# An expert loop in pairs of steps: down products two steps behind, all turns of a pair at its head, one identity residual less

## Chip, core and metric

One core of a Trainium2 chip (eight cores, two dies; the other seven are idle). The metric is the device time of one execution in microseconds; smaller is better. The kernel before takes 209.64 us in the median of three runs (209.48 to 209.82).

## What is computed

One transformer block on 16 sequences of 64 tokens, width 512, all in float32:

```python
x = x + attention(layernorm(x), ctx)           # one head, keys and values from ctx
h = layernorm(x)
gu = h @ shared_w_gate_up.T                    # shared expert, inner width 512
shared = silu(gu[:, :512]) * gu[:, 512:] @ shared_w_down.T
probs = softmax(h @ gate_w.T)                  # 16 experts
vals, idx = top_k(probs, 2); vals = vals / vals.sum()
for each token and each of its two experts e:  # expert's inner width 128
    gu = h @ w_gate_up[e].T                    # 512 -> 2 x 128
    out_e = silu(gu[:128]) * gu[128:] @ w_down[e].T
x = x + shared + sum(vals * out_e)
```

There are 1024 tokens, so 2048 pairs of a token and an expert. The change touches only the loop over the experts and the last sums.

## The kernel before, in words

**Up to the loop.** Attention, the layer norm, the router and the gate and up products of the shared expert take the first 110 us. The pairs of token and expert are sorted by expert into quarters of 32 rows, each quarter of one expert alone, and four quarters make one step of 128 rows. There are NS = 20 steps. All expert weights lie in SBUF by then (`moe_gu`, `moe_dn`).

**One step s** is worked on by all engines:

- GpSimd gathers 128 token rows from DRAM into `grow[s % 4]` (`gather`, L424) and later scatters the 128 result rows (`scatter`, L433). Its queue is written as gather(s), then scatter(s - BEHIND), with BEHIND = NG + 3 = 7.
- TensorE turns the gathered rows, four transposes of 128 x 128, into bank 4, 5, 2 or 3 (`turn`, L721). VectorE copies them to `gT[s % 4]` (`tokens_out`, L1258).
- TensorE multiplies them with the gate and up weights of four experts, quarter by quarter, into bank s % 2 (`gate_up`, L732). A product on a quarter is 32 columns of the array wide, and four of them, one for each quarter, run side by side. Quarter 0 reads `moe_gu` at an address in a register (the number of its expert). The other three read copies in `guW`, of which VectorE makes two (`copy_gu`, L1264) and ScalarE the third (`copy_gu`, L931). There are two sets of `guW`, so a copy for step s + 2 waits until gate_up(s) is done (`gu_done`).
- ScalarE takes the silu of the gate half (in its `step`, L961), VectorE multiplies it with the up half into `hh` (`mul_h`, L1240).
- TensorE turns `hh`: in even-numbered heads as one transpose (`turn_h_whole`, L747), elsewhere as four matrix products with the identity, 32 columns wide (`turn_h`, L752). Both write into columns 256 to 383 of bank s % 2. VectorE copies the result to `hT[s % 2]` (`out_h`, L1235).
- TensorE multiplies with the down weights (`down`, L759) into bank 6 + s % 2. It waits for `hT_out`, `dn1_out`, `dn23_out` and `y_out`. Its weights of quarters 1 to 3 are copies in `dnW`, of which there is **one set**: VectorE makes one (`copy_dn`, L1273), ScalarE two (`copy_dn`, L938, counted by `dn23_out`). Each copy waits until the down product before is done (`y_done`).
- ScalarE copies the result to `ys` (`out_y`, L944), from where it is scattered.

**The order on each engine** is written out by hand. TensorE (`step`, L769) runs gate_up(s) and then down(s - 1): the down product is one step behind. At the head of each even step it turns the rows of two coming steps. An odd step has its `turn_h` between the two halves of gate_up. ScalarE's `step` (L958) is silu(s), copy of `guW` for s + 2, two copies of `dnW` for s, out_y(s - 1). Before step s, `experts_of` (L271) loads four expert numbers into registers on each engine that needs them.

**After the loop** the shared expert's down product runs in eight tiles of 128 tokens (`shared_down`, L621), mixed at first with turn_h and down of the last step. VectorE sums: `combine(t)` (L1315) adds two scattered rows, each times its weight (two instructions, L1324), `add_shared(t)` (L1072) adds the product in PSUM (L1075). For a tile in RESIDUAL = (5, 6), L282, TensorE itself adds the residual `xs` with an identity product (L633), and combine reads the bank, so that add_shared falls away. SyncE loads the scattered rows back in eight DMAs (L342) and stores each finished tile (L345). Nearly all matrix products are issued at L452 (`mm`), so groups are told apart by the names of their tiles.

Of the kernel before, what the change touches and what calls it, by code (L numbers as in the profile page):

```python
# [14 lines left out]
P = 128  # L15


def xattn_moe(nc, x, ctx_t, ctx_n, wq, wk, bqk, gate_t, moe_gu_t, moe_dn_t, sh_gu_t, sh_dn_t, out):
# [4 lines left out]
    _, NT, D = x.shape  # L23
    T = NT * P
    C = D // P
# [19 lines left out]
    with ExitStack() as ctx:  # L45
# [211 lines left out]
        back_in = [sem(f"back_in{t}") for t in range(NT)]  # L257
        summed = [sem(f"summed{t}") for t in range(NT)]
# [23 lines left out]
        RESIDUAL = (5, 6)  # L282
# [8 lines left out]
        def _(sp):  # L291
# [49 lines left out]
            for t in range(NT):  # L341
                sp.dma_start(back[t][:], y_of[t]).then_inc(back_in[t], 16)  # L342
# [6 lines left out]
        def _(pool):  # L349
# [91 lines left out]
            BEHIND = NG + 3  # L441
# [8 lines left out]
        def _(pe):  # L450
# [268 lines left out]
            TB = (4, 5, 2, 3)  # L719

# [26 lines left out]
            def turn_h_whole(s):  # L747

                pe.wait_ge(h_ready, s + 1)
                nc.tensor.transpose(bank[s % 2][:, 2 * FE:2 * FE + P], hh[s % 2][:], ident[:]).then_inc(h_turned, 1)  # L750

            def turn_h(s):  # L752

                pe.wait_ge(h_ready, s + 1)
                for q in range(NQ):
                    last = mm(bank[s % 2][QR[q], 2 * FE:2 * FE + P], hh[s % 2][:, QR[q]], ident[:], True, True)
                last.then_inc(h_turned, 1)
# [11 lines left out]
            def step(s, before):  # L769
                e = experts_of(mybir.EngineType.PE, s)[0]  # L770
                if s and s % 2 == 0 and s + 2 < NS:
                    turn(s + 2)
                    turn(s + 3)
                    turn_h_whole(s - 1)
                gate_up(s, e, (0, 1))
                if s and (s % 2 or s + 2 >= NS):
                    turn_h(s - 1)
                gate_up(s, e, (2, 3))
                if s == 0:
                    turn(2)  # L780
                    turn(3)
                else:
                    down(s - 1, before)
                return e
# [8 lines left out]
            e = None  # L793
            for s in range(NS):
                e = step(s, e)
# [4 lines left out]
            down(NS - 1, e)  # L800
# [5 lines left out]
        def _(act):  # L806
# [151 lines left out]
            def step(s):  # L958
# [3 lines left out]
                if s + 2 < NS:  # L962
                    copy_gu(s + 2)
                if s == NS - 1:
                    down_hi(3)
                copy_dn(s, 2)
                copy_dn(s, 3)
                if s:
# [19 lines left out]
            for s in range(NS):  # L988
                step(s)
# [6 lines left out]
        def _(dve):  # L996
# [238 lines left out]
            def out_h(s):  # L1235
                dve.wait_ge(h_turned, s + 1)
                ge(dve, y_done, s - 1)
                nc.vector.tensor_copy(hT[s % 2][:], bank[s % 2][:, 2 * FE:2 * FE + P]).then_inc(hT_out, 1)
# [38 lines left out]
            def step(s):  # L1277
                mul_h(s)
                if s == NS - 1:
                    down_lo(2)  # L1280
                copy_dn(s)
                if s + 2 < NS:
                    copy_gu(s + 2, 1)
                if s < NS - 1:
                    out_h(s)
                if s + 2 < NS:
                    copy_gu(s + 2, 2)
                    tokens_out(s + 2)
                if s == 5:
                    inner_lo(0)  # L1290
                if s == NS - 3:
                    down_lo(0)
                if s == NS - 2:
                    down_lo(1)
# [13 lines left out]
            for s in range(NS):  # L1308
                step(s)
            out_h(NS - 1)  # L1310
# [24 lines left out]
            for what, t in ((combine, 0), (add_shared, 2), (combine, 1), (add_shared, 3), (combine, 2), (combine, 3),  # L1335
                            (add_shared, 4), (combine, 4), (combine, 5), (combine, 6), (combine, 7), (add_shared, 7)):
# [55 lines left out]
```

## Time and profile before

| what | value |
|---|---|
| median of 3 runs | 209.64 us (209.48 to 209.82) |
| the profiled execution's own time | 209.83 us |
| its span | 208.0 us |
| TensorE matrix products busy | 201.2 us (97%) |
| TensorE weight loads busy | 137.4 us (66%) |
| VectorE, ScalarE, GpSimd busy | 150.2, 107.4, 65.0 us |
| granted TensorE clock | 1.0 in every slice |
| chain that ended last | TensorE 88%, VectorE 3%, DMA 3%, ScalarE 2%, issue 1% |

The profile is of one execution. Its rows give start and length in microseconds from the start of the span. "issue" in a chain is time in which the engine waited for nothing that the profile shows as work. PE is TensorE's products, PEld its weight loads, PEldq its sequencer, DVE is VectorE, ACT ScalarE. A float32 product shows as two products, and one on four quarters as a row of "moe" (quarter 0) and a row of x3 (the copies), each twice. Instructions of one engine overlap a little in their rows, so the time that one takes from its engine is read from start to start.

### The profile page before, as it was taken

To read this page: it belongs to the slowest core of one execution; us is meant where nothing else is said; L and a number is where in the kernel's file an instruction comes from. 1 tells how busy PE (TensorE), PEld (TensorE's weight loads), DVE (VectorE), ACT (ScalarE), POOL (GpSimd) and SP (SyncE) were. 2 spreads that over 40 slices of the span, in tenths; PEclk is the share of its full clock that TensorE was granted. 3 is DMA by queue.
4 is the path that set the end of the run, shared out by engine and by line. 5 is a ranking of instruction groups with operands and counts; after the bars stand their busy time and mean duration, and the time that the engine had idled before them with its cause. 6 is when DMAs were issued, how large, how long until landed. Compare 5 with 4: busy or idle time off the path is not lost.

```text
span 208.0 us, 5034 instructions
## 1 busy us (share of the span) xinstructions
PE 201.2 (97%) x1894; PEld 137.4 (66%) x1894; DVE 150.2 (72%) x348; ACT 107.4 (52%) x186; POOL 65.0 (31%) x77
## 2 busy tenths in 40 slices
PE   7899999999999999999999999999999999999993
PEld 6676888778865867888786544554555453488771
DVE  1799797195719724889557878887879778769965
ACT  3558444637442533211143697889778879770000
POOL 1000677464602100000273354755474213410000
PEclk9999999999999999999999999999999999999999
DMA  5999991000299999980064335444544221239992
GB/s 136 356 406 423 435 410 68 0 3 0 54 411 441 428 321 428 394 356 2 2 167 139 101 130 176 149 124 150 191 154 115 93 104 70 87 116 361 364 365 109
DMA packets 11704, 43.36 MB, mean 208 GB/s; under 512 B 1568, under 2 KB 1568, under 8 KB 10272
## 3 DMA queue, kind: packets, MB, share of 16 engines
q1 hardware_dynamic: 7904, 31.50, 39.0%
q0 software_dynamic: 3200, 10.49, 15.3%
q10 hardware_dynamic: 576, 1.05, 1.8%
q8 instruction: 16, 0.26, 0.5%
q14 instruction: 8, 0.07, 0.1%
HBM read 33.59 MB, written 9.44 MB: 207 GB/s over the span
## 4 chain that ended last, share of the span: by engine, by line
PE 88%; DVE 3%; DMA 3%; ACT 2%; issue 1%; SPq 0%; DVEq 0%
PE bank L452 80%; PE bank L730 5%; DMA wq_raw<-wq 3%; PE bank L534 2%; DVE xs L1324 1%; DVE xT L1027 1%; PE bank L548 1%; ACT xn L828 1%; ACT kap L812 1%; ACT sh_gu L822 0%; PE bank L750 0%; SPq L293 0%; ACT wq L864 0%; PE bank L617 0%; DVE wq_sum L1085 0%
## 5 line engine op out<-in xcount | busy, mean ns | idle before, releaser
L452 PE MATMUL bank<-xT,sh_gu 128*128 128x512 f32 x192 | 46.0, 395 | 0.1
L452 PEld LDWEIGHTS bank<-xT,sh_gu 128*128 128x128 f32 x192 | 35.4, 188 | 7.8 <-DVE xT L1027 0.3
L452 PE MATMUL bank<-guW,gT 128*32 128x256 f32 x480 | 40.3, 381 | 0.0
L452 PE MATMUL bank<-moe_gu,gT 128*32 x160 | 39.9, 381 | 0.1
L428 POOL DMA_INDIRECT grow<-xn_dram,src_rows x20 | 20.1, 1006 | 41.4 <-DVE src_rows L1226 32.9
L436 POOL DMA_INDIRECT y_dram<-ys,dst_rows x20 | 20.2, 1008 | 32.4 <-ACT ys L947 32.4
L1269 DVE COPY guW<-moe_gu 128x1024 f32 x40 | 27.7, 697 | 3.0 <-issue 2.1
L452 PEld LDWEIGHTS bank<-moe_gu,gT 128*32 128x32 f32 x160 | 16.6, 110 | 16.6 <-issue 8.2
L935 ACT COPY guW<-moe_gu 128x1024 f32 x20 | 20.9, 1048 | 5.7 <-PE bank L452 3.8
L940 ACT COPY dnW<-moe_dn 128x512 f32 x40 | 22.7, 615 | 0.6 <-PE bank L452 0.6
L452 PE MATMUL bank<-moe_dn,hT 128*32 x40 | 20.6, 598 | 1.2
L452 PE MATMUL bank<-dnW,hT 128*32 128x512 f32 x120 | 21.0, 599 | 0.0
L452 PEld LDWEIGHTS bank<-guW,gT 128*32 128x32 f32 x480 | 18.4, 110 | 0.0
L1067 DVE TENSOR_TENSOR hsT<-bank,silu_s 128x512 f32<-128x512 f32 x8 | 5.5, 687 | 14.1 <-PE bank L452 14.1
L1261 DVE COPY gT<-bank 128x512 f32<-128x512 f32 x20 | 13.7, 685 | 0.5 <-PE bank L730 0.5
L452 PE MATMUL bank<-sh_dn_hi,hsT_hi 128*128 128x512 f32 x32 | 13.6, 426 | 0.0
L730 PEld LDWEIGHTS bank<-ident,grow 128*128 128x128 f32 x80 | 8.7, 140 | 7.4 <-issue 7.1
L853 ACT ACTIVATE silu_s<-bank 128x512 f32<-128x512 f32 x8 | 4.8, 595 | 16.9 <-PE bank L452 16.8
L961 ACT ACTIVATE sg<-bank 128x128 f32<-128x128 f32 x20 | 5.5, 277 | 14.5 <-PE bank L452 14.5
L452 PE MATMUL bank<-sh_dn_hi,hsT_lo 128*128 128x512 f32 x32 | 12.5, 392 | 0.0
L1275 DVE COPY dnW<-moe_dn 128x512 f32 x20 | 9.1, 454 | 4.8 <-PE bank L452 4.5
L452 PE MATMUL bank<-sh_dn_lo,hsT_hi 128*128 128x512 f32 x32 | 12.5, 391 | 0.0
(163 smaller groups left out, 354.2 us busy)
## 6 DMA issues: line engine op xcount, KB each, us to landing
moe_gu<-moe_gu_t SPq DMA_DIRECT2D x4, 2048.0 KB, 13.6
moe_dn<-moe_dn_t SPq DMA_DIRECT2D x2, 2048.0 KB, 8.0
back<-y_dram SPq DMA_DIRECT2D x8, 512.0 KB, 7.5
xs<-x SPq DMA_DIRECT2D x2, 1024.0 KB, 12.6
sh_raw<-sh_gu_t SPq DMA_DIRECT2D x1, 2048.0 KB, 12.2
ctxN<-ctx_n SPq DMA_DIRECT2D x1, 2048.0 KB, 13.1
xn_dram<-xn SPq DMA_DIRECT2D x2, 1024.0 KB, 15.1
out<-xs SPq DMA_DIRECT2D x8, 256.0 KB, 5.0
```

The costliest lines, as they stand in the source:

```text
L428: nc.gpsimd.indirect_dma_start(out=grow[s % NG][:], out_offset=None, in_=xn_dram, in_offset=bass.IndirectOffsetOnAxis(ap=src_rows[:, s:s + ...
L436: nc.gpsimd.indirect_dma_start(out=y_dram, out_offset=bass.IndirectOffsetOnAxis(ap=dst_rows[:, s:s + 1], axis=0), in_=ys[s % NY][:], in_of ...
L452: return nc.tensor.matmul(o, w, m, start=start, stop=stop)
L730: last = nc.tensor.transpose(b[:, c * P:(c + 1) * P], grow[s % NG][:, c * P:(c + 1) * P], ident[:])
L853: nc.scalar.activation(silu_s[n % 2][:], bank[2 * (n % 2)][:], ACT.Silu).then_inc(pair_silu, 1)
L935: nc.scalar.copy(guW[s % 2][2][:], moe_gu[:, bass.ds(e * GUW, GUW)].rearrange("p (c i) -> p c i", c=C))\
L940: nc.scalar.copy(dnW[q - 1][:], moe_dn[:, bass.ds(experts[s][q] * D, D)]).then_inc(dn23_out, 1)
L961: nc.scalar.activation(sg[s % 2][:], bank[s % 2][:, 0:FE], ACT.Silu).then_inc(silu_done, 1)
L1067: nc.vector.tensor_tensor(hsT[n // SC][:, n % SC, :], bank[2 * (n % 2) + 1][:], silu_s[n % 2][:], ALU.mult)\
L1261: nc.vector.tensor_copy(gT[s % 4][:], bank[(4, 5, 2, 3)[s % 4]][:].rearrange("p (c t) -> p c t", c=C))\
L1269: nc.vector.tensor_copy(guW[s % 2][q - 1][:], moe_gu[:, bass.ds(e * GUW, GUW)].rearrange("p (c i) -> p c i", c=C))\
L1275: nc.vector.tensor_copy(dnW[0][:], moe_dn[:, bass.ds(experts[s][1] * D, D)]).then_inc(dn1_out, 1)
```

## The change

TensorE works on pairs of steps (s, s + 1). All turns of a pair, turn_h(s - 2), turn(s + 2), turn(s + 3) and turn_h(s - 1), stand at its head, all as whole transposes. Then come gate_up(s), down(s - 2), gate_up(s + 1), down(s - 1): the down products are two steps behind. `turn_h` writes into the bank from which the tokens of step s + 2 were copied. ScalarE's and VectorE's orders are rewritten to match, GpSimd's scatters are eight steps behind the gathers, and the last pair has an order of its own. After the loop, tile 6 loses its identity product and gets an add_shared, and the first of the eight loads back is split into two.

```diff
-        RESIDUAL = (5, 6)
+        RESIDUAL = (5,)
+        TB = (4, 5, 2, 3)
+        def turned_h(s):
+            return bank[TB[(s + 2) % 4 if s + 2 < NS else s % 4]][:, 0:P]
...
-            for t in range(NT):
+            sp.dma_start(back[0][:, 0], y_of[0][:, 0]).then_inc(back_in[0], 16)
+            sp.dma_start(back[0][:, 1], y_of[0][:, 1]).then_inc(back_in_second, 16)
+            for t in range(1, NT):
                 sp.dma_start(back[t][:], y_of[t]).then_inc(back_in[t], 16)
...
-            BEHIND = NG + 3
+            BEHIND = NG + 4
...
-            def turn_h_whole(s):
+            def turn_h(s):
                 pe.wait_ge(h_ready, s + 1)
-                nc.tensor.transpose(bank[s % 2][:, 2 * FE:2 * FE + P], hh[s % 2][:], ident[:]).then_inc(h_turned, 1)
+                pe.wait_ge(gT_out, min(s + 3, NS))
+                nc.tensor.transpose(turned_h(s)[:], hh[s % 2][:], ident[:]).then_inc(h_turned, 1)
...
-            def step(s, before):          # TensorE
-                e = experts_of(mybir.EngineType.PE, s)[0]
-                if s and s % 2 == 0 and s + 2 < NS:
-                    turn(s + 2)
-                    turn(s + 3)
-                    turn_h_whole(s - 1)
-                gate_up(s, e, (0, 1))
-                if s and (s % 2 or s + 2 >= NS):
-                    turn_h(s - 1)
-                gate_up(s, e, (2, 3))
-                if s == 0:
-                    turn(2)
-                    turn(3)
-                else:
-                    down(s - 1, before)
+            def step_pair(s):
+                for i in (s, s + 1):
+                    expert[i] = experts_of(mybir.EngineType.PE, i)[0]
+                turn_h(s - 2)
+                if s + 2 < NS:
+                    turn(s + 2)
+                    turn(s + 3)
+                turn_h(s - 1)
+                if s + 2 < NS:
+                    gate_up(s, expert[s], ALL)
+                    down(s - 2, expert[s - 2])
+                    gate_up(s + 1, expert[s + 1], ALL)
+                    down(s - 1, expert[s - 1])
+                else:
+                    gate_up(s, expert[s], ALL[:1])
+                    down(s - 2, expert[s - 2])
+                    gate_up(s, expert[s], ALL[1:])
+                    down(s - 1, expert[s - 1])
+                    gate_up(s + 1, expert[s + 1], ALL[:2])
+                    turn_h_quarters(s)
+                    gate_up(s + 1, expert[s + 1], ALL[2:])
+                    down(s, expert[s])
...
+            gate_up(0, expert[0], ALL)    # ahead of the pairs
+            turn(2)
+            turn(3)
+            gate_up(1, expert[1], ALL)
+            for s in range(2, NS, 2):
+                step_pair(s)
             shared_down(0, (0,))
             turn_h(NS - 1)
...
+            def step_pair(s):             # ScalarE
+                last = s + 2 == NS
+                if last:
+                    copies_dn(s - 1)
+                    out_y(s - 2)
+                silu(s)
+                if not last:
+                    copy_gu(s + 2)
+                    if s:
+                        copies_dn(s - 1)
+                        out_y(s - 2)
+                else:
+                    down_hi(2)
+                    copies_dn(s)
+                    out_y(s - 1)
+                silu(s + 1)
+                if last:
+                    down_hi(3)
+                    copies_dn(s + 1)
+                    out_y(s)
+                else:
+                    copy_gu(s + 3)
+                    copies_dn(s)
+                    if s:
+                        out_y(s - 1)
                 if s == 4:
                     inner_hi(0)
                 if s == NS - 4:
...
                     down_hi(0)
-                if s == NS - 3:
                     down_hi(1)
-                if s == NS - 2:
-                    down_hi(2)
...
+            def step_pair(s):             # VectorE
+                last = s + 2 == NS
+                if s:
+                    out_h(s - 2)
+                    copy_gu(s + 1, 2)
+                    out_h(s - 1)
+                if last:
+                    copy_dn(s - 1)
+                    down_lo(0)
+                    mul_h(s)
+                    copy_dn(s)
+                    out_h(s)
+                    down_lo(1)
+                    mul_h(s + 1)
                     down_lo(2)
+                    copy_dn(s + 1)
+                    out_h(s + 1)
+                else:
+                    tokens_out(s + 2)
+                    mul_h(s)
+                    if s:
+                        copy_dn(s - 1)
+                    tokens_out(s + 3)
                     copy_gu(s + 2, 1)
                     copy_gu(s + 2, 2)
+                    mul_h(s + 1)
+                    copy_dn(s)
+                    copy_gu(s + 3, 1)
...
             def combine(t):
-                dve.wait_ge(back_in[t], 16)
                 for k in range(TOPK):
+                    dve.wait_ge(back_in_second if t == 0 and k == 1 else back_in[t], 16)
...
-                            (add_shared, 4), (combine, 4), (combine, 5), (combine, 6), (combine, 7), (add_shared, 7)):
+                            (add_shared, 4), (combine, 4), (combine, 5), (combine, 6), (add_shared, 6), (combine, 7),
+                            (add_shared, 7)):
```

## Rows read from the trace of the kernel before

**Rows 1.** Busy time in the stretch from the head of step 2 to step 18.

```profile
116.50:172.41 55.91, 54.83 (x781) 28.68 (x777) 45.16 (x97) 45.33 (x83) 27.48 (x28) 1.00 0.40 134
```

**Rows 2.** Timeline of TensorE over one pair: start us, us, engine line.

```profile
144.52 1.09 PE L730 MATMUL bank<-ident,grow 128*128 128x128 f32 x8
145.45 0.27 PE L750 MATMUL bank<-ident,hh 128*128 128x128 f32 x1
145.65 0.40 PE L452 MATMUL bank<-moe_gu,gT 128*32 x1
...
147.40 0.59 PE L452 MATMUL bank<-moe_dn,hT 128*32 x1
...
149.12 0.40 PE L452 MATMUL bank<-ident,hh 128*32 128x128 f32 x8
149.34 0.38 PE L452 MATMUL bank<-moe_gu,gT 128*32 x1
...
150.00 0.39 PE L452 MATMUL bank<-guW,gT 128*32 128x256 f32 x3
150.53 0.61 PE L452 MATMUL bank<-moe_dn,hT 128*32 x1
...
151.52 1.09 PE L730 MATMUL bank<-ident,grow 128*128 128x128 f32 x8
```

**Rows 3.** Timeline of ScalarE in the same pair.

```profile
147.65 0.28 ACT L961 ACTIVATE sg<-bank 128x128 f32<-128x128 f32 x1 [1.21 <-PE bank L452]
148.08 1.05 ACT L935 COPY guW<-moe_gu 128x1024 f32 x1 [0.15 <-issue]
149.03 1.13 ACT L940 COPY dnW<-moe_dn 128x512 f32 x2
150.07 0.58 ACT L947 COPY ys<-bank 128x512 f32<-128x512 f32 x1
150.55 0.28 ACT L961 ACTIVATE sg<-bank 128x128 f32<-128x128 f32 x1
```

**Rows 4.** TensorE's sequencer from 150 to 151 us: L762 and L273.

```profile
L762 PEldq EVENT_SEMAPHORE  x1: 51/51/51, 150.2 to 150.2; - x1
...
L273 PEldq TENSOR_LOAD <-quarter_exp x1: 331/331/331, 150.6 to 150.6; - x1
```

**Rows 5.** Timeline of TensorE in steps 0 to 2.

```profile
113.45 0.40 PE L452 MATMUL bank<-moe_gu,gT 128*32 x1
...
115.51 0.61 PE L452 MATMUL bank<-moe_dn,hT 128*32 x1
...
116.50 1.09 PE L730 MATMUL bank<-ident,grow 128*128 128x128 f32 x8
```

**Rows 6.** Timeline of VectorE in the same pair as rows 2.

```profile
151.76 0.43 DVE L1275 COPY dnW<-moe_dn 128x512 f32 x1 [0.31 <-PE bank L452]
152.28 0.69 DVE L1269 COPY guW<-moe_gu 128x1024 f32 x1
```

**Rows 7.** Timeline of TensorE from step 18 into the shared down product.

```profile
172.41 0.40 PE L452 MATMUL bank<-moe_gu,gT 128*32 x1
...
178.80 0.50 PE L452 MATMUL bank<-sh_dn_hi,hsT_hi 128*128 128x512 f32 x1
...
181.94 0.50 PE L452 MATMUL bank<-sh_dn_hi,hsT_hi 128*128 128x512 f32 x1
```

**Rows 8.** Timeline of TensorE at the end: tile 6's residual and tile 7.

```profile
200.68 1.02 PE L452 MATMUL bank<-xs,ident 128*128 128x512 f32 x2
...
201.77 0.40 PE L452 MATMUL bank<-sh_dn_lo,hsT_hi 128*128 128x512 f32 x1
...
204.07 0.39 PE L452 MATMUL bank<-sh_dn_hi,hsT_lo 128*128 128x512 f32 x1
```

**Rows 9.** Timeline of VectorE at the end.

```profile
201.81 0.75 DVE L1324 SCALAR_TENSOR_TENSOR xs<-back,wtop,bank 128x512 f32<-128x512 f32 x1 [1.94 <-PE bank L452]
...
204.90 0.69 DVE L1075 TENSOR_TENSOR xs<-bank,xs 128x512 f32<-128x512 f32 x1
```

More of the change, by code:

```diff
@@ L257, in xattn_moe @@
         back_in = [sem(f"back_in{t}") for t in range(NT)]
+        back_in_second = sem("back_in_second")
         summed = [sem(f"summed{t}") for t in range(NT)]
@@ L717, in _ @@
                 pe.wait_ge(ld[n], 16)
-            TB = (4, 5, 2, 3)
             def turn(s):
@@ L767, in down @@
                 last.then_inc(y_done, 1)
-            def step(s, before):
-                e = experts_of(mybir.EngineType.PE, s)[0]
-                if s and s % 2 == 0 and s + 2 < NS:
+            ALL = tuple(range(C))
+            expert = {}
+            def step_pair(s):
[3 more added lines that the diff above has]
+                if s + 2 < NS:
                     turn(s + 2)
                     turn(s + 3)
-                    turn_h_whole(s - 1)
-                gate_up(s, e, (0, 1))
-                if s and (s % 2 or s + 2 >= NS):
-                    turn_h(s - 1)
-                gate_up(s, e, (2, 3))
-                if s == 0:
-                    turn(2)
-                    turn(3)
-                else:
-                    down(s - 1, before)
-                return e
+                turn_h(s - 1)
[4 more added lines that the diff above has]
+                    down(s - 1, expert[s - 1])
+                else:
+                    gate_up(s, expert[s], ALL[:1])
[6 more added lines that the diff above has]
+                    down(s, expert[s])
             shared(1, 3, 0)
@@ L792, in _ @@
             pe.wait_ge(pair_out, 2 * SC - 1)
-            e = None
-            for s in range(NS):
-                e = step(s, e)
+            for i in range(2):
+                expert[i] = experts_of(mybir.EngineType.PE, i)[0]
+            gate_up(0, expert[0], ALL)
[4 more added lines that the diff above has]
+                step_pair(s)
             shared_down(0, (0,))
@@ L799, in _ @@
             shared_down(0, (1,))
-            down(NS - 1, e)
+            down(NS - 1, expert[NS - 1])
             shared_down(0, (2, 3))
@@ L956, in inner_hi, with silu @@
                 nc.scalar.copy(hsT_hi[t][:], hsT[t // HALF][:, :, r]).then_inc(hs_hi, 1)
-            def step(s):
+            def silu(s):
                 act.wait_ge(gu_done, s + 1)
@@ L987, in _ @@
             act.wait_ge(pair_out, 2 * SC)
-            for s in range(NS):
-                step(s)
+            for s in range(0, NS, 2):
+                step_pair(s)
             inner_hi(1)
@@ L1237, in out_h @@
                 ge(dve, y_done, s - 1)
-                nc.vector.tensor_copy(hT[s % 2][:], bank[s % 2][:, 2 * FE:2 * FE + P]).then_inc(hT_out, 1)
+                nc.vector.tensor_copy(hT[s % 2][:], turned_h(s)).then_inc(hT_out, 1)
             def mul_h(s):
@@ L1275, in copy_dn @@
                 nc.vector.tensor_copy(dnW[0][:], moe_dn[:, bass.ds(experts[s][1] * D, D)]).then_inc(dn1_out, 1)
-            def step(s):
-                mul_h(s)
-                if s == NS - 1:
-                    down_lo(2)
-                copy_dn(s)
-                if s + 2 < NS:
+            def step_pair(s):
[12 more added lines that the diff above has]
+                    mul_h(s + 1)
+                    down_lo(2)
+                    copy_dn(s + 1)
[6 more added lines that the diff above has]
+                    tokens_out(s + 3)
                     copy_gu(s + 2, 1)
-                if s < NS - 1:
-                    out_h(s)
-                if s + 2 < NS:
                     copy_gu(s + 2, 2)
-                    tokens_out(s + 2)
-                if s == 5:
+                    mul_h(s + 1)
+                    copy_dn(s)
+                    copy_gu(s + 3, 1)
+                if s == 6:
                     inner_lo(0)
[L1291 to L1294, printed above, removed]
             dve.wait_ge(exp_table, 1)
@@ L1307, in _ @@
             tokens_out(1)
-            for s in range(NS):
-                step(s)
-            out_h(NS - 1)
+            for s in range(0, NS, 2):
+                step_pair(s)
             down_lo(3)
```

11 lines of the change are left out of this document (4 added, 7 removed).

## The prediction, made before the changed kernel was run

> **What bounds it now.** I read the busy time by stretch first. From the head of step 2 to step 18, eight pairs take 55.91 us, and TensorE shows products in all but 1.1 us [rows 1]. Whoever stops there calls the loop bound by TensorE, and then each product taken out pays. The clock is 1.00 throughout, so no clock is to be won. The timeline of one pair says more. It repeats after 7.00 us (144.52 to 151.52, start to start) [rows 2]: 0.93 for eight transposes (0.12 each), 0.20 for the whole turn of hh with the change to narrow products behind it, 1.75 for gate_up(s), 0.86 for down(s - 1), 0.86 for half of gate_up(s + 1) (147.40 to 149.12 is 1.72 for both), 0.22 for the narrow turn, 0.86 for the other half, then down(s) at 150.53. The half's last group starts at 150.00 and a group takes 0.215, so down could start at 150.21: it is 0.32 late. From 150.53 to the next head are 0.99, of which 0.87 are the down product and 0.12 the change of array shape.
>
> Who holds the 0.32? ScalarE's timeline and the sequencer's [rows 3, 4]. ScalarE's second dnW copy ends at 149.03 + 1.13 = 150.16. The wait of L762, which is that for dn23_out, is over at 150.2, and down starts 0.37 after the copy's end. So the pair is a closed chain, and TensorE's 97% hides it: gate_up(s) starts at 145.65, silu 2.00 later (147.65), copy of guW 0.43, dnW copies 0.95, their end 1.13, down 0.37, next head 0.99, next gate_up 1.13. The sum is 2.00 + 0.43 + 0.95 + 1.13 + 0.37 + 0.99 + 1.13 = 7.00, the period itself. Work of TensorE between gate_up(s) and down(s), 2.80 us, lies beside this chain.
>
> Here the Trainium skill speaks, in "Perfetto Trace Analysis", section "Identifying the Most-Contended Engine": products' busy share is no good measure of TensorE's headroom, the share of weight loads is better. It is 28.68 of 55.91, 51% [rows 1]; the trace agrees. By products' share alone the change would gain the sum of rival A, by the skill's measure there is no such gain.
>
> **The change in a pair.** New order: turn_h(s - 2), eight transposes, turn_h(s - 1), gate_up(s), down(s - 2), gate_up(s + 1), down(s - 1). TensorE alone would need 0.12 + 0.93 + 0.20 + 1.75 + 0.86 + 1.72 + 0.99 = 6.57 us, 0.43 less. The chain through ScalarE is kept link by link, though. ScalarE still does silu(s), copy of guW, two dnW copies, and those are now for s - 1, for which the second down product of the pair waits. What changes:
> - the narrow turn (0.22) goes from beside the chain: it was hidden, so it gives nothing; down(s - 1) is now late by 0.32 + 0.22 = 0.54;
> - one more whole transpose stands at the head, on the chain: +0.12 less what rounding hides, I take 0.11.
> So a pair takes 7.11. In times from its head: gate_up(s) 1.25, silu 3.25, copy of guW 3.68, dnW copies 4.63 to 5.76, out_y 5.67, down(s - 1) 6.13, next head 7.12.
>
> Is a new wait late as well? dnW copies for s - 1 also wait for down(s - 2): it starts at 3.00, and a copy can start 1.23 after a down product's start (150.53 to 151.76) [rows 2, 6], so at 4.23, ahead of 4.63. ScalarE goes on with silu(s + 1) 6.15, guW 6.49, dnW for s 7.44 to 8.57, out_y to 9.05, and the next silu comes at 10.36: it has over 1 us in hand, which also holds inner_hi(0). VectorE, from the head: dnW copy 0.24, guW 0.76 (0.52 behind it) [rows 6], out_h(s - 2) 1.36, guW 1.56, out_h(s - 1) 2.16. The first down product asks at 3.00, gate_up(s + 1) at 3.86: hidden, with 1.3 us and more as cover. `turn_h`'s new wait for gT_out is for copies of the pair before, over 1 us earlier. GpSimd: gather(s + 3) stands behind scatter(s - 6), whose rows are ready in pair s - 4, two pairs ahead of the use, so the scatter being eight behind costs nothing.
>
> At the head two loads of expert numbers stand one behind the other. One takes 0.33 [rows 4] and was covered by the 0.99 of the down product. Sequencer steps between 150.2 and 150.53 (two waits and an address) cost about 0.1 each, twice the 0.05 that a row shows. I get 0.08 to the first load, 2 x 0.39, one wait 0.1: 0.96 of 0.99. I take nothing for it. Bounds: 0 below (a load can't speed the array) and 0.15 a pair above (one or two waits more).
>
> **Start.** In step 1 the turn of hh and down(0) go: gate_up(1) runs from 113.45 to 115.18, plus 0.11 for the shape: the first pair's head is at 115.29, not 116.50 [rows 5]: -1.21, all of it work put off. ScalarE makes the dnW copies for 0 now behind silu(1) and guW: silu 115.43, guW 115.86, dnW 116.81 to 117.94, so down(0) may start at 118.31. It is asked for at 115.29 + 3.00 = 118.29. Nothing lost. Eight pairs of 7.11 lead to 172.17 for the head of step 18.
>
> **Last pair**, from its head: two whole turns 0.32, a quarter of gate_up(18) to 0.77. down(16) waits for dnW copies for 16, which end at 8.57 - 7.11 = 1.46, so it starts at 1.83: 1.06 of idle. Rest of gate_up(18) from 2.70 to 4.01. Copies for 17 start 1.27 behind down(16), 3.1 to 4.23, down(17) at 4.60: 0.59 idle. Half of gate_up(19) from 5.47, narrow turn 6.33, half to 7.42, down(18) 7.42 (its copies end at 7.0), shared product at 8.41. There a chunk, a turn and a chunk follow, with two changes of shape less, but dnW copies for 19 start at 8.69, end 9.82, down(19) 10.19, and the shared product goes on at 11.18. Before, 172.41 to 181.94 are 9.53 [rows 7]. So that point comes at 172.17 + 11.18 = 183.35, **1.41 later** than 181.94: -1.21 at the start, +0.97 over the pairs (8 x 0.11 and 0.09 for a head that step 18 didn't have), +1.65 in the last pair.
>
> **Tail.** Tile 6's identity product starts at 200.68 and the second product behind it at 201.77, 1.09 where a plain one takes 0.23: 0.86 saved on TensorE [rows 8]. It ends at 204.46 + 1.41 - 0.86 = 205.01. Before, VectorE idled 1.94 for tile 6, then four combines (201.81 to 204.90, 0.77 each) kept the last add back to 204.90 though TensorE had ended at 204.46 [rows 9]. Now it works on from 199.86: four combines and one add (0.65) end at 203.6, plus 1.41 is 205.0, about when TensorE ends. The last add starts at 205.09, 0.08 behind TensorE, for 204.90. The tail gives back 1.22 and costs nothing more, the split load only brings its first half sooner. Ends of that term: 0.86 (products alone) and 1.3.
>
> **Sum:** +1.41 - 1.22 = +0.19. The profiled execution took 209.83, so 210.0; its span of 208.0 becomes 208.2. The median of the runs is 0.19 lower, so 209.85, written 209.9. About 0.2% (0.42 us) is what a measurement can tell from no change here.
>
> **Rivals.** *A, the chain through ScalarE isn't what holds down.* For it: down starts 0.14 after the last narrow product ends (150.39), which could be the array's own. Against it: rows 3 and 4, and the sum of 7.00. If only the narrow turn pays, a pair takes 7.00 - 0.22 + 0.11 = 6.89, eight of them 55.12, and the last part loses its two stalls: 11.18 - 1.65 = 9.53. 115.29 + 55.12 + 9.53 = 179.94 is 2.00 ahead of 181.94; with the tail's 1.22 that is 209.64 - 3.22 = 206.4. At TensorE's own 6.57 a pair it would be 203.9.
>
> *B, slower: the sequencer sets the head.* It decides when two loads and their waits take over 0.99 behind the late start of down(s - 1), whose lateness means that the sequencer can't run ahead. At two more waits it is 0.1 to 0.15 late, eight times and once in the last pair: +0.9 to +1.35, 210.8 to 211.2. For it: 0.96 of 0.99 is my own count. Against it: the wait may be folded into the transpose. The Trainium skill ("Perfetto Trace Analysis", "Per-engine timelines") says that a sequencer-only instruction has a tail which the profile doesn't show; the 0.05 rows that cost 0.1 agree.
>
> **Numbers.** Forecast 0.62, own range 209.2 to 210.8 (0.05 either way in each of eight pairs, 0.4 in the last part, 0.36 in the tail); A 0.15; B 0.18; 0.05 for what I don't see. Within the forecast about half lies within 0.42 us. Faster 0.25, same 0.35, slower 0.40. The range for 8 in 10 takes in B and some of a shorter chain, and leaves out A: 208.2 to 211.3.
>
> **What would show it.** Heads 7.1 us apart from 115.3 on; down(s - 1) half a microsecond late in each pair, starting 0.37 after a dnW copy's end; two stalls in the last pair of 1.1 and 0.6; no wait of VectorE of 1.9 for tile 6. It is wrong if heads stand 6.6 to 6.9 apart (A), or if transposes start over 1.0 after down(s - 1) (B), or if another engine ends a wait in the middle of the pair.

## The result, and the profile of the changed kernel

The changed kernel takes **212.17 us** in the median of four runs (211.14 to 213.71), the kernel before, timed beside it, 209.56 (209.26 to 209.82). The ratio is 1.0127, 95% interval 1.0102 to 1.0152: slower by 2.6 us, and above the range. The profiled execution took 212.8 us with a span of 211.1. Busy times and the ends of chains, from the page of the profile:

```profile
PE 199.1 (94%) x1815; PEld 136.4 (65%) x1815; DVE 150.2 (71%) x349; ACT 107.3 (51%) x186; POOL 65.3 (31%) x77
...
PE 69%; ACT 10%; DVE 7%; issue 6%; DMA 5%; ACTq 1%; POOL 0%; SPq 0%; DVEq 0%; POOLq 0%
```

TensorE's share of the chain fell from 88% to 69%, and 5% is now DMA behind the loop, the last scatter and the loads back. In this trace the first gate_up starts at 110.02, before at 110.56. Over all traces here this start lies between 109.88 (experiment 3) and 110.92 (experiment 8), though the code up to there is the same. So a difference of two traces, and to some extent one of two medians, holds some tenths that are not the edit's. Where I take them out, by setting the start to that of the kernel before, I say "counted from the loop's start".

**The loop is as forecast.** One pair on TensorE, from its head to the next (timeline; L461 is `mm`, L758 `turn_h`):

```profile
128.99 0.33 PE L758 MATMUL bank<-ident,hh 128*128 128x128 f32 x1
...
130.23 0.40 PE L461 MATMUL bank<-moe_gu,gT 128*32 x1
...
134.35 0.38 PE L461 MATMUL bank<-moe_gu,gT 128*32 x1
...
135.10 0.61 PE L461 MATMUL bank<-moe_dn,hT 128*32 x1 [0.35 <-ACT dnW L963]
...
136.10 0.33 PE L758 MATMUL bank<-ident,hh 128*128 128x128 f32 x1
```

and ScalarE in it (L984 silu, L958 copy of `guW`, L963 copies of `dnW`):

```profile
132.23 0.28 ACT L984 ACTIVATE sg<-bank 128x128 f32<-128x128 f32 x1 [0.90 <-PE bank L461]
132.66 1.05 ACT L958 COPY guW<-moe_gu 128x1024 f32 x1 [0.16 <-issue]
133.62 1.13 ACT L963 COPY dnW<-moe_dn 128x512 f32 x2
```

From here on heads stand 7.11 apart (the first two pairs take 7.00 and 7.22); the pair before was 7.00 [rows 2]. The last gate_up group of the pair starts at 134.35 and takes 0.215, so down(s - 1) could start at 134.57. It starts at 135.10, 0.53 late (forecast 0.54) and 0.35 behind the end of the second dnW copy, 133.62 + 1.13 = 134.75. The chain is link by link that of rows 3.

**The last pair is 0.2 worse than forecast.**

```profile
171.66 0.44 PE L758 MATMUL bank<-ident,hh 128*128 128x128 f32 x2
173.80 0.61 PE L461 MATMUL bank<-moe_dn,hT 128*32 x1 [1.13 <-DVE hT L1280]
...
176.51 0.61 PE L461 MATMUL bank<-moe_dn,hT 128*32 x1 [0.35 <-ACT dnW L963]
...
183.02 0.50 PE L461 MATMUL bank<-sh_dn_hi,hsT_hi 128*128 128x512 f32 x1
```

From its head to the point where the shared product goes on are 11.36 us; the forecast had 11.18, and 9.53 was the time before [rows 7]. down(16) starts 2.14 behind the head, not 1.83, and what it waits for is hT. VectorE shows why:

```profile
171.90 0.43 DVE L1317 COPY dnW<-moe_dn 128x512 f32 x1 [0.60 <-PE bank L461]
172.77 0.69 DVE L1311 COPY guW<-moe_gu 128x1024 f32 x1 [0.44 <-issue]
173.38 0.28 DVE L1280 COPY hT<-bank 128x128 f32<-128x128 f32 x1
```

The copy of hT stands behind a guW copy that starts 0.87 behind the dnW copy, where it was 0.52 in rows 6. So hT is copied 1.72 behind the head and not 1.36, as forecast, and down(16) follows that copy by 0.42. The one load of expert numbers ahead of the guW copy is over at 172.26; why VectorE's sequencer goes on only at 172.66 the trace doesn't show. The guW copy waits in all nine traces of the new loop here (0.36 to 0.45).

**The tail is where the rest went.** VectorE (L1377 combine, L1117 add_shared) and SyncE's loads (L348 and L349 the two halves, L351 the others):

```profile
189.93 1.62 DVE L1377 SCALAR_TENSOR_TENSOR xs<-back,wtop,xs 128x512 f32<-128x512 f32 x2
...
194.95 1.61 DVE L1377 SCALAR_TENSOR_TENSOR xs<-back,wtop,xs 128x512 f32<-128x512 f32 x2 [2.80 <-DMA back<-y_dram]
...
207.94 0.69 DVE L1117 TENSOR_TENSOR xs<-bank,xs 128x512 f32<-128x512 f32 x1
```

```profile
187.32 0.33 SPq L348 DMA_DIRECT2D back<-y_dram  x1
187.70 0.43 SPq L349 DMA_DIRECT2D back<-y_dram  x1
188.17 5.17 SPq L351 DMA_DIRECT2D back<-y_dram  x7
```

VectorE no longer waits 1.94 for tile 6 [rows 9], but 2.80 for the load of tile 1, and TensorE's last product, at 204.23, is 3.7 ahead of the last add. Before, the last add followed that product by 0.83 [rows 8, 9].

### The profile page after: what moved, and what is told of

It is laid out like the page before. It is cut to its first block, busy times and chain, and to the rows that moved or that the text cites. A ratio compares the mean times of both kernels' runs of the same rounds, so it can differ in the third digit from the quotient of the medians.

```text
span 211.1 us, 4905 instructions
## 1 busy us (share of the span) xinstructions
PE 199.1 (94%) x1815; PEld 136.4 (65%) x1815; DVE 150.2 (71%) x349; ACT 107.3 (51%) x186; POOL 65.3 (31%) x77
## 4 chain that ended last, share of the span: by engine, by line
PE 69%; ACT 10%; DVE 7%; issue 6%; DMA 5%; ACTq 1%; POOL 0%; SPq 0%; DVEq 0%; POOLq 0%
PE bank L461 61%; ACT dnW L963 5%; PE bank L737 4%; DVE xs L1377 4%; DMA back<-y_dram 3%; ACT guW L958 2%; PE bank L543 2%; DMA y_dram<-ys,dst_rows 2%; PE bank L758 1%; DVE xs L1117 1%; DVE xT L1069 1%; ACT sg L984 1%; PE bank L557 1%; ACT xn L851 1%; ACT kap L835 1%
## 5 line engine op out<-in xcount | busy, mean ns | idle before, releaser
L461 PE MATMUL bank<-xT,sh_gu 128*128 128x512 f32 x192 | 46.0, 394 | 0.1
L461 PEld LDWEIGHTS bank<-xT,sh_gu 128*128 128x128 f32 x192 | 35.4, 188 | 7.8 <-DVE xT L1069 0.3
L461 PE MATMUL bank<-guW,gT 128*32 128x256 f32 x480 | 38.7, 381 | 0.0
L461 PE MATMUL bank<-moe_gu,gT 128*32 x160 | 38.4, 381 | 0.0
L437 POOL DMA_INDIRECT grow<-xn_dram,src_rows x20 | 20.6, 1030 | 41.4 <-DVE src_rows L1268 32.9
L461 PEld LDWEIGHTS bank<-moe_gu,gT 128*32 128x32 f32 x160 | 16.7, 110 | 17.7 <-issue 7.8
L1311 DVE COPY guW<-moe_gu 128x1024 f32 x40 | 26.9, 694 | 1.5 <-issue 0.9
L461 PE MATMUL bank<-moe_dn,hT 128*32 x40 | 20.6, 598 | 4.2 <-ACT dnW L963 3.1
L958 ACT COPY guW<-moe_gu 128x1024 f32 x20 | 20.9, 1047 | 5.5 <-PE bank L461 3.8
L963 ACT COPY dnW<-moe_dn 128x512 f32 x40 | 22.8, 616 | 1.1 <-PE bank L461 1.0
L461 PE MATMUL bank<-dnW,hT 128*32 128x512 f32 x120 | 21.1, 599 | 0.0
L461 PEld LDWEIGHTS bank<-guW,gT 128*32 128x32 f32 x480 | 18.7, 110 | 0.0
L984 ACT ACTIVATE sg<-bank 128x128 f32<-128x128 f32 x20 | 5.6, 278 | 16.3 <-PE bank L461 16.3
L1377 DVE SCALAR_TENSOR_TENSOR xs<-back,wtop,xs 128x512 f32<-128x512 f32 x15 | 11.1, 749 | 3.7 <-DMA back<-y_dram 2.8
L461 PE MATMUL bank<-sh_dn_hi,hsT_hi 128*128 128x512 f32 x32 | 13.2, 411 | 0.0
L461 PE MATMUL bank<-sh_dn_hi,hsT_lo 128*128 128x512 f32 x32 | 12.5, 391 | 0.0
L461 PE MATMUL bank<-sh_dn_lo,hsT_hi 128*128 128x512 f32 x32 | 12.5, 390 | 0.0
```

What stands on the lines that cost most here:

```text
L437: nc.gpsimd.indirect_dma_start(out=grow[s % NG][:], out_offset=None, in_=xn_dram, in_offset=bass.IndirectOffsetOnAxis(ap=src_rows[:, s:s + ...
L461: return nc.tensor.matmul(o, w, m, start=start, stop=stop)
L958: nc.scalar.copy(guW[s % 2][2][:], moe_gu[:, bass.ds(e * GUW, GUW)].rearrange("p (c i) -> p c i", c=C))\
L963: nc.scalar.copy(dnW[q - 1][:], moe_dn[:, bass.ds(experts[s][q] * D, D)]).then_inc(dn23_out, 1)
L1311: nc.vector.tensor_copy(guW[s % 2][q - 1][:], moe_gu[:, bass.ds(e * GUW, GUW)].rearrange("p (c i) -> p c i", c=C))\
```

## The experiments

Each kernel was timed beside the kernel before (209.57 to 209.61). "Changed" is the kernel after the change.

**1. The changed kernel again.** No edit.

> The changed kernel once more. Its first profile had the loop as forecast (heads 7.11 us apart) and then 2.8 us of VectorE waiting for the second load back (landed 194.95, issued 188.17). Theory 'chance': that wait is of one execution; the runs scatter by 2 us or more and this profile shows another wait (0 to 3 us). Theory 'cause in the kernel': a wait of 2.5 to 3 us for the same load again, and 2.3 to 2.8 us slower than before in the median.

Measured: 211.94 (211.77 to 212.37), ratio 1.0112 (1.0097 to 1.0127). VectorE again waits for the load of tile 1, this time 2.20, and the kernel is 2.4 us slower than the one before, so the cause lies in the kernel. This median is the base for the edits below.

**2. The first load in one piece.**

```diff
-            sp.dma_start(back[0][:, 0], y_of[0][:, 0]).then_inc(back_in[0], 16)
-            sp.dma_start(back[0][:, 1], y_of[0][:, 1]).then_inc(back_in_second, 16)
-            for t in range(1, NT):
+            for t in range(NT):
                 sp.dma_start(back[t][:], y_of[t]).then_inc(back_in[t], 16)
...
             def combine(t):
+                dve.wait_ge(back_in[t], 16)
                 for k in range(TOPK):
-                    dve.wait_ge(back_in_second if t == 0 and k == 1 else back_in[t], 16)
```

> The changed kernel with the first load back in one piece again (eight loads, as before). Theory 'split': the ninth load and the half-sized ones set two DMA engines behind; without the split every load lands within 1.5 us on all engines, VectorE's wait for the second load falls from 2.8 to under 0.3 us, and the kernel takes 209.6 to 210.2 us. Rival 'end of the loop': the two last scatters come 1.6 us apart (2.0 before) right ahead of the loads; then the wait stays at 2 to 3 us and the time at 211.5 to 212.5.

Measured: 210.60 (210.45 to 211.11), ratio 1.005 (1.0037 to 1.0063). The split costs 1.34 us. The wait for the second load is gone, as theory 'split' had it, but the time is 0.4 above its range; where this 0.4 comes from is told under "The saving" below. VectorE here (L1375 combine, L1115 add_shared):

```profile
191.21 1.54 DVE L1375 SCALAR_TENSOR_TENSOR xs<-back,wtop,xs 128x512 f32<-128x512 f32 x2 [0.94 <-DMA back<-y_dram]
...
193.26 1.53 DVE L1375 SCALAR_TENSOR_TENSOR xs<-back,wtop,xs 128x512 f32<-128x512 f32 x2
...
205.78 0.69 DVE L1115 TENSOR_TENSOR xs<-bank,xs 128x512 f32<-128x512 f32 x1
```

Counted from the loop's start (110.32 here), the first combine starts 0.98 later than in the changed kernel, the second 1.99 earlier, and from there VectorE never waits for a load. Two combine instructions take 1.54, not 1.62.

**3. The tail edit alone, in the old loop.** The kernel before with RESIDUAL = (5,) and add_shared(6), first load whole.

> The kernel before with tile 6's identity product taken out and its add_shared put in, loads unsplit, loop unchanged. Theory: TensorE is done 0.86 us sooner, VectorE's 1.9 us wait for tile 6 goes, last add 1.2 us sooner: 208.4 us (208.2 to 208.7). Rival: VectorE has no room for one more add and the gain is under 0.4 us.

Measured: 208.2 (208.1 to 208.31), ratio 0.9933 (0.992 to 0.9946): -1.37, where 1.22 was forecast for it. The wait for tile 6 is gone. But in this trace the loop starts at 109.88, 0.68 sooner than in that of the kernel before. Counted from the loop's start the last add comes at 203.91 (203.23 + 0.68) for 204.90, so by rows the edit gives 0.99.

**4. The same with the split.**

> The loop of before with the new tail (208.20 us by itself) and the first load back split in two. Theory 'the split by itself holds engines back': some of the 16 landings of the second load come 1 us or more behind the rest here too, VectorE waits 1 to 2.5 us for it, 209.2 to 210.5 us. Rival 'split only hurts behind the new loop': 208.0 to 208.4 us, no wait over 0.5.

Measured: 209.87 (209.11 to 210.71), ratio 1.001 (0.9995 to 1.0025). The split costs 1.67 in the old loop too, so it isn't the new loop that makes it dear. VectorE waits 0.77 for the load of tile 1, less than either expectation's 1 to 2.5; the profiled execution (209.32) was one of the quicker ones.

**5. The new loop alone.** The changed kernel with RESIDUAL = (5, 6), no add_shared(6), first load whole.

> The new loop alone: tile 6 keeps its identity product, the load is in one piece. The shared product goes on 1.65 us later against the loop's start, VectorE has 1.9 us of idle for tile 6 to take up a late load. Theory 'tail bound by TensorE': before + 1.5 to 1.7 us, 211.0 to 211.3. Rival 'tail bound by the last scatter and the loads': 211.5 or more. Beside the 210.60 of the one with both, this gives what the tail edit saves behind the new loop (1.37 behind the old).

Measured: 211.07 (211.01 to 211.27), ratio 1.0069 (1.0056 to 1.0082). The loop costs +1.46. From here to experiment 2 is the tail edit behind the new loop: -0.47, a third of what it gives behind the old one by the medians, and half of it by rows counted from the loop's start (0.49 of 0.99). VectorE's wait for tile 6 is 1.43 here instead of 1.94:

```profile
203.31 0.75 DVE L1375 SCALAR_TENSOR_TENSOR xs<-back,wtop,bank 128x512 f32<-128x512 f32 x1 [1.43 <-PE bank L459]
```

**6. ScalarE's dnW copies ahead of its guW copy**, in the changed kernel:

```diff
                 if not last:
-                    copy_gu(s + 2)
                     if s:
                         copies_dn(s - 1)
+                    copy_gu(s + 2)
+                    if s:
                         out_y(s - 2)
```

> The changed kernel, but in every pair except the last ScalarE makes the two dnW copies for s - 1 ahead of the guW copy for s + 2. Theory 'chain through ScalarE': the guW copy (0.95 us) leaves the chain gate_up(s), silu, guW, dnW, down(s - 1); the copies can start 1.23 us after down(s - 2) starts, 4.23 from the head, end 5.36, down(s - 1) 5.73 instead of 6.13; heads 6.6 to 6.75 us apart instead of 7.11, the step 18 head 3 us sooner, time 2.5 to 3.5 us under the changed kernel's. Rival 'array': down starts when the array is free plus a constant and the copies don't matter: heads stay 7.1 apart, no difference.

Measured: 208.37 (208.07 to 209.28), ratio 0.9947 (0.9931 to 0.9964), 3.57 below experiment 1. One pair of TensorE and its ScalarE:

```profile
134.82 0.33 PE L758 MATMUL bank<-ident,hh 128*128 128x128 f32 x1
...
140.58 0.61 PE L461 MATMUL bank<-moe_dn,hT 128*32 x1
...
141.57 0.33 PE L758 MATMUL bank<-ident,hh 128*128 128x128 f32 x1
```

```profile
138.06 0.28 ACT L984 ACTIVATE sg<-bank 128x128 f32<-128x128 f32 x1 [0.53 <-PE bank L461]
139.01 1.14 ACT L963 COPY dnW<-moe_dn 128x512 f32 x2 [0.67 <-PE bank L461]
140.05 1.04 ACT L958 COPY guW<-moe_gu 128x1024 f32 x1
```

Heads are 6.63 to 6.75 apart: with the same products on TensorE, in the same order, 0.36 to 0.48 a pair are gone. This shows that the chain through ScalarE set the pair. Now the copies wait 0.67 for the first down product, and after them the second is late by 0.1, in the pair shown by 0.19. Not all of the 3.57 is the order of the copies. Counted from the loop's start, the head of step 18 comes 3.42 sooner than in experiment 1; the last pair, whose order is the old one, gives 0.6 of that back: a turn at its head waits 0.30 for `hh`, and its first down product starts 2.57 behind the head, not 2.14. And VectorE waited 0.92 for the load of tile 1 in this trace and 2.20 in that of experiment 1, a difference that the edit wasn't made for.

**7. The same with the first load whole.**

> The changed kernel with both: the dnW copies for s - 1 ahead of the guW copy, and the load back in one piece. If the two costs are independent: 208.37 - 1.3 = 207.1 us (206.9 to 207.5), under the kernel before and under the new tail alone. If the split's cost was mostly slack there: 207.9 to 208.4.

Measured: 207.6 (207.36 to 207.84), ratio 0.9905 (0.9891 to 0.9919), between the two expectations: here the split costs 0.77, not 1.34 (in experiment 6's trace the load of tile 1 was late by 0.92 only). Beside experiment 2, where neither has the split, the new order gives 3.0 us. That is its cleanest price in the new loop.

**8. The second turn of a pair back off the chain.** Experiment 2's kernel with turn_h(s - 1) as four narrow products between down(s - 2) and gate_up(s + 1), and VectorE's out_h(s - 1) behind mul_h(s):

```diff
-                turn_h(s - 1)
+                if s + 2 >= NS:
+                    turn_h(s - 1)
...
                     down(s - 2, expert[s - 2])
+                    turn_h_quarters(s - 1)
                     gate_up(s + 1, expert[s + 1], ALL)
```

> The changed kernel with one load, and in every pair but the last the second turn of hh goes from the head to between down(s - 2) and gate_up(s + 1), as four narrow products. Theory 'chain through ScalarE': the narrow products (0.22 us) lie beside the chain and cost nothing, the whole turn (0.11) leaves it: heads 7.00 apart instead of 7.11, down(s - 1) late by 0.32 instead of 0.54, 0.9 us sooner: 209.7 us. Rival 'TensorE's own work': 0.11 more a pair, 211.5 us.

Measured: 209.06 (208.87 to 209.83), ratio 0.9978 (0.9969 to 0.9986), 1.54 below experiment 2. TensorE's heads and narrow turns:

```profile
129.56 0.33 PE L756 MATMUL bank<-ident,hh 128*128 128x128 f32 x1
...
133.30 0.40 PE L459 MATMUL bank<-ident,hh 128*32 128x128 f32 x8
...
136.56 0.33 PE L756 MATMUL bank<-ident,hh 128*128 128x128 f32 x1
...
143.56 0.33 PE L756 MATMUL bank<-ident,hh 128*128 128x128 f32 x1
```

Heads are 7.00 apart (the first pair takes 6.89): a turn that takes 0.22 beside the chain costs nothing, the 0.11 at the head costs 0.11. Counted from the loop's start that is 1.02 over eight pairs (the head of step 18 at 171.20 for 172.22). Another 0.68 comes from the last scatter, from whose start to the first load are 2.79 and not 3.47 (below), and 0.26 goes to a first load that takes longer.

**9. The halves on the last tile.** Experiment 2's kernel with loads 0 to 6 whole and tile 7 in two halves.

> The changed kernel with the loads of its first seven tiles whole and that of the eighth and last in two halves: nine loads as in the change, but the halves come last. Theory 1: it is the two short loads at the front, one behind the other while the last scatter still runs, that make some engines late; then the eight whole loads land as in the kernel with one load (VectorE's combine of tile 0 within 1.0 us of its own, pitch of the combines 1.5), and the time is 210.6 like that kernel's, within 0.4. Theory 2: nine loads instead of eight cost by their number, wherever the halves stand; then it takes 211.5 to 212.1. Rival: the last tile's halves are the last to land, so VectorE waits for the second one at the very end: 0.3 to 1.0 over 210.6, with an idle time ahead of combine(7) that names the load.

Measured: 211.1 (210.81 to 211.57), ratio 1.0077 (1.0064 to 1.0089). VectorE doesn't wait for the last tile, and the second combine follows the first without a gap:

```profile
190.83 1.62 DVE L1377 SCALAR_TENSOR_TENSOR xs<-back,wtop,xs 128x512 f32<-128x512 f32 x2 [0.58 <-DMA back<-y_dram]
...
192.97 1.59 DVE L1377 SCALAR_TENSOR_TENSOR xs<-back,wtop,xs 128x512 f32<-128x512 f32 x2
```

The loads are fine, but the time is 0.5 over experiment 2, just outside theory 1 (210.2 to 211.0) and below theory 2. It lies in the rival's range, but the rival's sign, a wait for the last load, isn't there. The reason is in the lengths: two combine instructions again take 1.59 to 1.62, not 1.54. The edit had moved the wait for the load into the loop over k, so that VectorE waits (for a semaphore long raised) ahead of the second instruction in every tile.

**10. That wait in tile 0 alone**, the halves in front as in the changed kernel:

```diff
-                    dve.wait_ge(back_in_second if t == 0 and k == 1 else back_in[t], 16)
+                    if k == 0:
+                        dve.wait_ge(back_in[t], 16)
+                    elif t == 0:
+                        dve.wait_ge(back_in_second, 16)
```

> The changed kernel, the load of tile 0 in two halves as it is there, but VectorE's second instruction of a combine waits for a semaphore in tile 0 alone, not in all eight tiles. In the kernels with the split two combine instructions take 1.61 from start to end, in those without it 1.54 (four: 3.11 and 2.98), also where the halves come last. Theory 1: the wait ahead of the second instruction costs that 0.07, in each of the seven tiles behind the first: combines back at 1.54 for two, and 0.45 to 0.55 us less than the changed kernel, 211.4 to 211.7; what is left over the kernel with one load (0.8) is the second load landing late. Rival: the combines are longer because the loads write to the same memory meanwhile; then they stay at 1.61 and the time stays at 211.9 to 212.2. In both VectorE waits 2 us or more for the load of tile 1.

Measured: 211.12 (210.71 to 212.47), ratio 1.0083 (1.006 to 1.0107), 0.82 below experiment 1. VectorE (L1380 combine):

```profile
190.14 0.75 DVE L1380 SCALAR_TENSOR_TENSOR xs<-back,wtop,xs 128x512 f32<-128x512 f32 x1
191.25 0.75 DVE L1380 SCALAR_TENSOR_TENSOR xs<-back,wtop,xs 128x512 f32<-128x512 f32 x1 [0.36 <-DMA back<-y_dram]
...
193.48 1.54 DVE L1380 SCALAR_TENSOR_TENSOR xs<-back,wtop,xs 128x512 f32<-128x512 f32 x2 [0.88 <-DMA back<-y_dram]
...
206.00 0.69 DVE L1117 TENSOR_TENSOR xs<-bank,xs 128x512 f32<-128x512 f32 x1
```

The pairs are back at 1.54: it was the wait, not the memory, as theory 1 had it, though the time fell by more than its 0.45 to 0.55. From the combine of tile 1 to the last add are 12.52 (193.48 to 206.00), in the changed kernel 12.99 (194.95 to 207.94), so the waits cost 0.47. The load of tile 1 is late by 0.88 only, where I had expected 2 or more in either case; this lateness differs from run to run (0.77 in experiment 4, 2.20 and 2.80 in the two of the changed kernel).

**11. The old loop with ScalarE's copies in the new order.** Experiment 3's kernel (the kernel before with the tail edit, whole load) and

```diff
-                if s + 2 < NS:
-                    copy_gu(s + 2)
                 if s == NS - 1:
                     down_hi(3)
                 copy_dn(s, 2)
                 copy_dn(s, 3)
+                if s + 2 < NS:
+                    copy_gu(s + 2)
```

> The old loop with the change's tail edit and the first load whole (208.2 us so far), and ScalarE's two dnW copies for step s ahead of its guW copy for step s + 2. In the old loop down(s) of the odd half starts 0.32 late in each pair, 0.37 after the second dnW copy ends. By my theory (closed chain through ScalarE) the copies can start as soon as down(s - 1) lets them, about 1.0 after silu starts rather than 1.4, so the 0.32 goes: heads 6.68 to 6.72 apart instead of 7.00, nine pairs give 2.5 to 2.9 us, 205.3 to 205.7 us. Rival 1: ScalarE becomes the bound, since it now waits for down(s - 1) and then has the guW copy still to do ahead of the next silu: heads 6.8 to 7.0 apart, 206.5 to 208.2. Rival 2: the guW copy comes too late for the next gate_up (idle time there that names guW): no gain or a loss, 208.2 or more.

Measured: **206.2** (205.99 to 206.75), ratio **0.9846** (0.983 to 0.9861): the fastest of all, 3.4 us under the kernel before and 2.0 under experiment 3. TensorE and ScalarE (lines as in rows 2 and 3):

```profile
142.94 1.09 PE L730 MATMUL bank<-ident,grow 128*128 128x128 f32 x8
...
148.41 0.38 PE L452 MATMUL bank<-moe_gu,gT 128*32 x1
...
148.63 0.59 PE L452 MATMUL bank<-moe_dn,hT 128*32 x1
...
149.60 1.09 PE L730 MATMUL bank<-ident,grow 128*128 128x128 f32 x8
```

```profile
146.08 0.28 ACT L961 ACTIVATE sg<-bank 128x128 f32<-128x128 f32 x1 [0.34 <-PE bank L452]
147.02 1.14 ACT L940 COPY dnW<-moe_dn 128x512 f32 x2 [0.67 <-PE bank L452]
148.07 1.04 ACT L935 COPY guW<-moe_gu 128x1024 f32 x1
```

The pair takes 6.66. down(s) starts 0.22 behind the last gate_up group (148.41 to 148.63), the array's own pace: the 0.32 of rows 2 are gone. The time is 0.5 over what I had expected, and two stalls account for it. A cast that ScalarE makes once stands ahead of silu in one pair, VectorE's product for `hh` waits for silu, and that pair takes 7.05 (129.24 to 136.29) in place of 6.66. And a down product in the last pair waits for hT, 0.57 late:

```profile
129.12 0.61 ACT L956 CAST hsT_hi<-hsT 128x512 fp32r<-128x512 f32 x1
...
129.95 0.29 DVE L1243 TENSOR_TENSOR hh<-bank,sg 128x128 f32<-128x128 f32 x1 [0.67 <-ACT sg L961]
...
172.32 0.61 PE L452 MATMUL bank<-moe_dn,hT 128*32 x1 [0.39 <-DVE hT L1238]
```

Nine times 0.32, less 0.39 and 0.57, is 1.92; counted from the loop's start the shared product starts 1.80 sooner than in experiment 3 (66.37 us into the loop for 68.17).

## Why the prediction was wrong

**Bound, pair, rivals: right.** 7.11 a pair, down(s - 1) late by 0.53, heads 0.99 to 1.00 behind it. Experiment 8 took one link of 0.11 off, and the pair fell by 0.11. Experiments 6 and 11 took the guW copy off the chain, and the pair fell until another limit held it, TensorE's own pace in experiment 11. So rival A falls (heads at 6.89 or 6.57) and rival B too: from down(s - 1) at 135.10 to the head at 136.10 are 1.00, and two register loads in a row cost nothing. The trace agrees with the rule of the Trainium skill ("Perfetto Trace Analysis", "Identifying the Most-Contended Engine") that was cited: with products shown 97% of the time there were still 0.34 us in each pair to be had, and no product was taken out for it. That the change itself would gain nothing in a pair doesn't follow from the share of weight loads, though the prediction puts it so: it follows from the chain of rows 3.

**Start and eight pairs: right.** Counted from the loop's start, the head of step 18 comes at 172.20 (171.66 + 0.54), forecast 172.17. The first two pairs are 7.00 and 7.22, and together make up for it.

**Last pair: +0.2.** I had listed hT for down(16) as "hidden, with 1.3 us and more as cover". The cover is the whole of gate_up(s); in the last pair only a quarter of it stands ahead of down(16). By the forecast's own times hT would still have been ready at 1.36 + 0.42 = 1.78, just ahead of the 1.83 for the dnW copies. The guW copy ahead of it came 0.35 later than counted, and with no cover left that costs 0.31 at down(16), of which 0.18 are left at the end. Why it came later stays open. The loop as a whole: forecast +1.41, measured +1.46 by the medians.

**Tail: the step that failed.** It read: "The tail gives back 1.22 and costs nothing more, the split load only brings its first half sooner." By medians it gives back 0.47 and costs 1.34. Step by step from the medians (the intervals of neighbours in the last three rows touch or overlap, so the single steps are known to a few tenths only; the split's 1.34 and 1.67 as a whole are clear of it):

| kernel | us | step |
|---|---|---|
| before | 209.6 | |
| new loop (5) | 211.07 | +1.46 |
| and tail edit (2) | 210.60 | -0.47 |
| and two short loads in front (10) | 211.12 | +0.52 |
| and the wait in each combine (1) | 211.94 | +0.82 |

*The saving.* As soon as VectorE doesn't wait for tile 6, nothing in the tail waits for TensorE any more. In experiments 2, 3, 7 and 8, with either loop, the last add starts 14.57 behind the first combine (191.21 to 205.78 in experiment 2), in experiment 11 14.60. The end is then set by when the first load lands. I had moved that with TensorE, by 1.41. But it hangs on the last scatter. Counted from the loop's start the shared product goes on 1.64 later in experiment 2, SyncE's loads are issued 2.31 later (187.81 + 0.24 against 185.74):

```profile
182.94 0.97 POOL L436 DMA_INDIRECT y_dram<-ys,dst_rows  x1 [1.01 <-ACT ys L947]
185.74 4.07 SPq L342 DMA_DIRECT2D back<-y_dram  x8
```

are the last scatter and the loads of the kernel before, 2.80 apart; in experiment 2 they are

```profile
184.34 0.97 POOL L443 DMA_INDIRECT y_dram<-ys,dst_rows  x1 [0.61 <-ACT ys L968]
187.81 4.05 SPq L349 DMA_DIRECT2D back<-y_dram  x8
```

3.47 apart. So VectorE starts its chain 2.43 later (191.45 against 189.02), not 1.41, and what it still idled for tile 6 behind the new loop was 1.43, not 1.94.

*The split.* I had costed it at nothing, since its first half comes sooner. It does (counted from the loop's start 190.47 for the first combine, 191.45 in experiment 2), but the first combine was not what the end hung on: the load of tile 1 was, queued behind the halves, and it came later. Its price is the +0.52 above. I had also read the moved wait as no change, since it is one line moved by one level; it is eight waits on the engine that sets the end. By rows that is 0.47 of the +0.82. The other 0.35 isn't explained; the lateness of the load of tile 1 differs by more than that between traces of kernels with the same loads.

Without the split the forecast of 209.9 stands against 210.60. On the rows of experiment 2 the last add starts at 206.02 counted from the loop's start (205.78 + 0.24), where 205.09 was forecast: 0.93 later, of which 0.23 are there when the shared product goes on (1.64 against 1.41), 0.67 are the scatter's, and 0.12 the load's own, less 0.09, by which the forecast had TensorE end behind VectorE's chain. The medians show 0.70 of it.

## What to carry to other kernels

When a wait is taken away, ask what the engine that waited will then be bound by, and follow that one back to its own start: here VectorE's 14.57 us hung on a scatter and a load, which came later by 1.0 more than TensorE did. When an engine is the last to end, each instruction and wait in its loop counts, a satisfied one too. And if a closed chain holds an engine that looks 97% busy, the cheapest cure may be to change the order on another engine: two copies ahead of one gave 3.0 us in the new loop and 2.0 in the old one, with no product changed.

## What the runs showed of the hardware

- **A wait already satisfied costs 0.07 us on VectorE** between two combine instructions: 1.54 for two without it (experiments 2 and 10), 1.61 with it (experiments 1 and 9); 2.98 for four with two waits fewer, 3.11 for four.
- **Two short loads in front slow the ones behind them.** In the first 8 us from the issue of the first load, the five traces with the halves in front move 2.09 to 2.36 MB, the seven with whole loads 2.42 to 2.58, and experiment 9, whose halves come last, 2.39 (sums of the windows of 2 us). VectorE waits for the load of tile 1 in all of the five (0.77 to 2.80) and in none of the other eight. The time from issue to landing of the whole loads says the same less sharply: in the median 7.6 to 9.2 with the halves in front, 6.8 to 7.7 without. The ends of it, the changed kernel and experiment 2, and then experiment 9:

```profile
back<-y_dram SPq DMA_DIRECT2D x7, 512.0 KB, 9.2
```

```profile
back<-y_dram SPq DMA_DIRECT2D x8, 512.0 KB, 6.8
```

```profile
back<-y_dram SPq DMA_DIRECT2D x7, 512.0 KB, 7.1
```

  Experiment 9 points to their place and not their number. Why the DMA engines lose time there stays open.
- **The last scatter takes one of two times until the loads can go**, from its start to the first load's issue: 2.8 in the kernel before and in experiments 3, 4, 8 and 11, 3.3 to 3.5 in the changed kernel and experiments 2, 5, 6, 7, 9 and 10. In all the slow ones one instruction fetch (queue 8, 0.02 MB) falls between the scatter's start and the first load's issue, in the fast ones none does. That is a coincidence without exception in these thirteen traces, and not a cause shown: no run was made to move the fetch alone.
